# Graph attention in two layers: the second layer's queries in four buffers, its mask rows through a ring of three

**Trace summary.** The page is one execution under the profiler, slowest core; times in us unless marked ns, Lnnn a source line. Parts: engine busy times, 40 slices in busy tenths (PEclk is TensorE's granted clock), DMA queues, the critical chain, the costliest instruction groups (busy, mean ns, idle before and its releaser), DMA issues.

```text
span 5032.8 us, 130841 instructions
## 1 busy us (share of the span) xinstructions
PE 4610.0 (92%) x43788; PEld 2228.4 (44%) x43788; DVE 3457.4 (69%) x7237; ACT 3111.0 (62%) x5769; POOL 3456.3 (69%) x2969
## 2 busy tenths in 40 slices
PE   6699999999999699599999999999999999998998
PEld 3222222222222244155555555555555555555554
DVE  4399999999998433666657557558557467566566
ACT  3455555555555333277777677677677677677775
POOL 2377777767677200188888788788788788788786
PEclk9899999999999899699999999999999999999999
DMA  3244545535542233624324234234324234234233
GB/s 129 80 153 140 150 126 159 150 129 153 148 129 85 87 111 105 187 76 123 112 83 140 83 102 135 88 89 134 97 81 148 86 88 136 84 99 135 83 108 116
DMA packets 424778, 584.56 MB, mean 116 GB/s; under 512 B 45633, under 2 KB 234049, under 8 KB 419073
## 3 DMA queue, kind: packets, MB, share of 16 engines
q1 hardware_dynamic: 418816, 558.72, 36.8%
q0 software_dynamic: 5120, 16.78, 1.2%
q10 hardware_dynamic: 128, 0.13, 0.0%
HBM read 498.66 MB, written 76.82 MB: 114 GB/s over the span
## 4 chain that ended last, share of the span: by engine, by line
POOL 43%; issue 16%; POOLq 1%; PE 0%; DVE 0%; DVEq 0%
POOL d_PL L1316 43%; POOLq L1315 1%; PE d_misc L1598 0%; DVE d_xr L1457 0%; POOLq L1110 0%; PE d_misc L1591 0%; POOLq L1322 0%; DVE d_oN L1450 0%; DVE d_oR L1442 0%; DVE d_oN L1448 0%; DVE d_oC L1434 0%; PE d_acc L1582 0%; DVE d_rd L1440 0%; DVEq L1456 0%; DVEq L1439 0%
## 5 line engine op out<-in xcount | busy, mean ns | idle before, releaser
L1316 POOL TENSOR_TENSOR d_PL<-d_PF,d_PH 128x512 f16<-128x512 f32 x2048 | 2357.8, 1175 | 705.5 <-ACT d_PH L1358 701.0
L1416 DVE CUSTOM_DVE_ANT_0 d_junk<-d_gd,d_MR 128x512 bf16<-128x512 f32 x2112 | 1442.4, 690 | 825.2 <-PE d_gd L1538 742.4
L1354 ACT ACTIVATE d_PF<-d_sc 128x512 f32<-128x512 f32 x2048 | 1231.1, 601 | 841.5 <-PE d_sc L1555 823.5
L748 DVE SCALAR_TENSOR_TENSOR b_P<-b_R,u,b_A 128x512 f32<-128x512 f32 x1792 | 1196.7, 742 | 95.5 <-ACT b_A L651 49.6
L1358 ACT ACTIVATE d_PH<-d_sc 128x512 f16<-128x512 f32 x2048 | 1235.8, 603 | 0.0
L1538 PE MATMUL d_gd<-d_KA,d_QA 128*128 128x512 f16 x2112 | 829.8, 393 | 200.0 <-DMA d_QL<-scratch_ql 140.0
L792 PE MATMUL b_acc<-b_P,V 128*64 128x512 f32 x4096 | 949.8, 603 | 47.0 <-DVE b_P L748 28.6
L1553 PE MATMUL d_sc<-d_QA,d_KA 128*128 128x512 f16 x2048 | 794.2, 388 | 34.9 <-issue 23.8
L1554 PE MATMUL d_sc<-d_QL,d_KB 128*128 128x512 f16 x2048 | 791.9, 387 | 0.0
L1555 PE MATMUL d_sc<-d_MT,d_idm 128*128 128x512 bf16 x2048 | 790.8, 386 | 0.0
L1574 PE MATMUL d_acc<-d_V,d_PH 128*128 128x64 f16 x8192 | 653.3, 195 | 0.0
(11 more groups left out here) (131 smaller groups left out, 3956.5 us busy)
## 6 DMA issues: line engine op xcount, KB each, us to landing
d_stage<-in_adj SPq DMA_DIRECT2D x288, 256.0 KB, 3.3
d_V<-scratch_v SPq DMA_DIRECT2D x131, 520.0 KB, 4.8
b_stage<-in_adjT SPq DMA_DIRECT2D x128, 512.0 KB, 5.0
b_rows<-in_adj SPq DMA_DIRECT2D x112, 512.0 KB, 4.1
d_MT<-scratch_mt SPq DMA_DIRECT2D x35, 1024.0 KB, 6.1
d_KA<-scratch_kh SPq DMA_DIRECT2D x272, 128.0 KB, 3.0
d_KA<-scratch_kl SPq DMA_DIRECT2D x272, 128.0 KB, 3.2
d_KB<-scratch_kh SPq DMA_DIRECT2D x264, 128.0 KB, 3.3
```

What stands on the lines that cost most here:

```text
L748: nc.vector.scalar_tensor_tensor(out=PT[:, m % P_STEPS, h, :], in0=R[:, par, h, :], scalar=T["u"][:, m, h:h + 1], in1=A[m % A_RING][:, :], ...
L1316: eng.tensor_tensor(PL[:, t % H_RING, :], PF[:, t % F_RING, :], PH[:, t % H_RING, :], ALU.subtract).then_inc(s_lowp if by_pool(t) else s_l ...
L1354: nc.scalar.activation(PF[:, t % F_RING, :], sc[t % 2][:, :], ACT.Exp, scale=EXP_SCALE)
L1416: nc.vector.tensor_tensor_reduce(out=junk[:, gi % 2, :], in0=gd[gi % 2][:, :], in1=MR[:, s, c * QB:(c + 1) * QB], scale=1.0, scalar=-3.0e3 ...
```

**Old kernel.**

- time, median of 3 (lowest to highest): 5037.2 us (5032.5 to 5038.3)
- profiled execution: its own time, span: 5034.5 us, 5032.8 us
- busy: TensorE, VectorE, ScalarE, GpSimd: 92%, 69%, 62%, 69%
- first and last key-query score matmul (L1553) start at: 2100.4 us, 5002.5 us
- a step of layer 1 (2902 us over 1024 steps): 2.83 us
- chain that ended last: GpSimd L1316 43%, issue 16%
- GpSimd L1316, low halves: 2048 of 1175 ns
- TensorE's granted clock, mean: 0.963

**Computes.**

```python
# layer 0
h = relu(layernorm(x))
data1 = (h @ W.T + b).reshape(N, 8, 64)
e = leaky(src.T[:, :, None] + trg.T[:, None, :]) + adj[None]      # slope 0.01
x = x + softmax(e) @ data1                                        # per head
# layer 1
h = relu(layernorm(x))
adj1 = maximum(adj, eye(N))
keys, queries, values = h @ Wks, h @ Wqs, h @ Wvs                 # 8 heads of 64
atts = queries @ keys.T / 8 - 1e16 * (1 - adj1)
x = x + sum_over_heads(softmax(atts) @ values @ Wo)
```

**Modification.** The queries of layer 1 get one buffer and one semaphore for each of the four pairs (QA, QL) in place of two by parity. They are loaded in step 12 of a pair, for the pair after the next; before the first block two pairs are loaded. The staging ring of mask rows (S_RING) has three pieces in place of six. The 16-bit identity, an input that was loaded once, is gone, and the scaled identity of the mask matmul is made from the 32-bit one.

```diff
@@ -124,7 +124,6 @@
         @block.sync
         def _(sp):
             sp.dma_start(T["identf"][:, :], DR["identf"]).then_inc(s_w, 16)
-            sp.dma_start(T["identb"][:, :], DR["identb"]).then_inc(s_w, 16)
             sp.dma_start(wT[:, :, :], DR["W0T"].rearrange("(c p) n -> p c n", p=P)).then_inc(s_w, 16)
             sp.dma_start(wn[:, :, :], DR["W0"].rearrange("(c p) n -> p c n", p=P)).then_inc(s_w, 16)
             sp.dma_start(pj[:, :, :], DR["proj"].rearrange("(c p) n -> p c n", p=P)).then_inc(s_w, 16)
@@ -1075,7 +1074,8 @@
     FIRST_G, LAST_G = 2, 28
     CROW_STEP = 30
     MT_LATE = 10
-    S_RING = 6
+    Q_STEP = 12
+    S_RING = 3
     K = D + 1
     O_SCALE = 16.0
     COPY_STEP, NORM_STEP, TURN_STEP, BACK_STEP, WO_STEP, STORE_STEP = LAG, 3, 5, 7, 11, 28
@@ -1120,8 +1120,8 @@
         KA = sb("d_KA", [P, 2, 2, N], F16)
         KB = sb("d_KB", [P, 2, N], F16)
         V = sb("d_V", [P, NT, 2, VK], F16)
-        QA = sb("d_QA", [P, 2, 2, QB], F16)
-        QL = sb("d_QL", [P, 2, 2, QB], F16)
+        QA = sb("d_QA", [P, HP, 2, QB], F16)
+        QL = sb("d_QL", [P, HP, 2, QB], F16)
         MR = sb("d_MR", [P, SUB, N], BF16)
         MT = sb("d_MT", [P, NT, QB], BF16)
         stage = sb("d_stage", [P, S_RING, CW])
@@ -1155,7 +1155,7 @@
         s_set = sem("constants_set")
         s_oNh = sem("normalised_high")
         s_KA = [[sem(f"ka_in{par}{i}") for i in range(GROUPS)] for par in range(2)]
-        s_Q = [sem(f"q_in{i}") for i in range(2)]
+        s_Q = [sem(f"q_in{i}") for i in range(HP)]
         s_KB = [sem(f"kb_in{i}") for i in range(GROUPS)]
         s_V = [sem(f"v_in{i}") for i in range(GROUPS)]
         s_MT = [sem(f"mask_in{i}") for i in range(GROUPS)]
@@ -1192,12 +1192,12 @@
                 sp.dma_start(KA[0:D, par, x, cols], DR["kh"][row:row + D, cols]).then_inc(s_KA[par][i], 16)
                 sp.dma_start(KA[D:P, par, x, cols], DR["kl"][row:row + D, cols]).then_inc(s_KA[par][i], 16)
 
-        def load_q(sp, par, hp, nb):
+        def load_q(sp, hp, nb):
             for x in range(2):
                 row = (2 * hp + x) * D
                 for half in range(2):
-                    sp.dma_start(QA[half * D:(half + 1) * D, par, x, :], DR["qh"][row:row + D, bass.ds(nb * QB, QB)]).then_inc(s_Q[par], 16)
-                sp.dma_start(QL[0:D, par, x, :], DR["ql"][row:row + D, bass.ds(nb * QB, QB)]).then_inc(s_Q[par], 16)
+                    sp.dma_start(QA[half * D:(half + 1) * D, hp, x, :], DR["qh"][row:row + D, bass.ds(nb * QB, QB)]).then_inc(s_Q[hp], 16)
+                sp.dma_start(QL[0:D, hp, x, :], DR["ql"][row:row + D, bass.ds(nb * QB, QB)]).then_inc(s_Q[hp], 16)
 
         def load_kb(sp, hp, i):
             cols = slice(i * PER * P, (i + 1) * PER * P)
@@ -1236,7 +1236,8 @@
             load_diagonals(sp, 0)
             for ci in range(S_RING):
                 load_chunk(sp, 0, ci)
-            load_q(sp, 0, 0, 0)
+            for hp in range(2):
+                load_q(sp, hp, 0)
             for i in range(GROUPS):
                 load_ka(sp, 0, 0, i)
             for ci in range(S_RING, CHUNKS):
@@ -1258,13 +1259,13 @@
 
             def body(nb, first):
                 for hp in range(HP):
-                    nxt, par = (hp + 1) % HP, (hp + 1) % 2
+                    nxt = (hp + 1) % HP
                     for mb in range(NT):
                         step = hp * NT + mb
-                        if mb == 0:
+                        if mb == Q_STEP:
 
                             wait_apart(sp, s_S, nb * TILES + (hp * PAIR + CREDIT), s_passed)
-                            load_q(sp, par, nxt, nb if hp < HP - 1 else (nb + 1) % NB)
+                            load_q(sp, (hp + 2) % HP, nb if hp < HP - 2 else (nb + 1) % NB)
                         if mb % PER == PER - 1:
 
                             sp.wait_ge(s_S, nb * TILES + (hp * PAIR + 2 * (mb + 1) + CREDIT))
@@ -1304,7 +1305,8 @@
             for par in range(2):
                 for i in range(GROUPS):
                     sp.wait_ge(s_KA[par][i], 64 * (2 * NB + 1))
-                sp.wait_ge(s_Q[par], 96 * (2 * NB + 1 - par))
+            for hp in range(HP):
+                sp.wait_ge(s_Q[hp], 96 * (NB + (1 if hp < 2 else 0)))
             for i in range(GROUPS):
                 sp.wait_ge(s_KB[i], 32 * (HP * NB + 1))
                 sp.wait_ge(s_V[i], 16 * (HP * NB + (1 if i < GROUPS - 1 else 0)))
@@ -1370,7 +1372,7 @@
             nc.vector.memset(KB[D:D + 2, :, :], C_ROW).then_inc(s_set, 1)
             nc.vector.memset(shift[D:D + 2, :], P_SHIFT / C_ROW).then_inc(s_set, 1)
             nc.vector.tensor_copy(only[D:D + 2, :], T["identf"][D:D + 2, D:D + 2]).then_inc(s_set, 1)
-            nc.vector.tensor_scalar(idm[:, :], T["identb"][:, :], -MASK_FLOOR, None, ALU.mult).then_inc(s_set, 1)
+            nc.vector.tensor_scalar(idm[:, :], T["identf"][:, :], -MASK_FLOOR, None, ALU.mult).then_inc(s_set, 1)
             dve.wait_ge(s_const, 16 * 2)
             dve.wait_ge(s_set, 7)
             nc.vector.scalar_tensor_tensor(out=woS[:, 1, :, :], in0=xr[:, :, :], scalar=W_SCALE, in1=woS[:, 0, :, :],
@@ -1422,11 +1424,11 @@
                     dve.wait_ge(s_cm, it + 1)
                     nc.vector.tensor_scalar(cmh[:, :, :].rearrange("p s x -> p x s"), cm[:, :, :], -1.0 / C_ROW, None, ALU.mult).then_inc(s_cmh, 1)
 
-            def copy_crows(it, par):
+            def copy_crows(it, hp):
 
                 dve.wait_ge(s_crow, it + 1)
                 for x in range(2):
-                    nc.vector.tensor_scalar(QL[D:D + 2, par, x, :], gd[0][D:D + 2, :], shift[D:D + 2, :], only[D:D + 2, x:x + 1],
+                    nc.vector.tensor_scalar(QL[D:D + 2, hp, x, :], gd[0][D:D + 2, :], shift[D:D + 2, :], only[D:D + 2, x:x + 1],
                                             ALU.add, ALU.mult).then_inc(s_crowc, 1)
 
             def copy_acc(nb, hp):
@@ -1501,7 +1503,7 @@
                                 count = nb * MASK_OPS + (MASK_OPS + 2 + ROW_OPS * row) if hp == HP - 1 and gi % (2 * MC) == 0 else None
                                 guard(nb * HP + (hp + 1), gi, count)
                         if mb == CROW_STEP:
-                            copy_crows(nb * HP + (hp + 1), (hp + 1) % 2)
+                            copy_crows(nb * HP + (hp + 1), (hp + 1) % HP)
                         if step == SETUP_STEP:
                             mask_setup(nb + 1, (nb + 1) % NB)
                         for ci in range(CHUNKS):
@@ -1526,16 +1528,17 @@
             pe.sem_inc(s_used, H_STEPS)
             pe.sem_inc(s_m1w, 1)
 
-            def guard(it, par, gi, count):
+            def guard(it, nxt, gi, count, blk):
+                par = nxt % 2
                 s, x, c = gi // (2 * MC), gi // MC % 2, gi % MC
                 if gi == 0:
-                    pe.wait_ge(s_Q[par], count * 96 + 96)
+                    pe.wait_ge(s_Q[nxt], blk * 96 + 96)
                 if s == 0 and x == 0 and c % (MC // GROUPS) == 0:
                     pe.wait_ge(s_KA[par][c // (MC // GROUPS)], count * 64 + 64)
                 if gi >= 2 or not isinstance(it, int):
 
                     pe.wait_ge(s_gm, it * GUARDS + (gi - 1))
-                nc.tensor.matmul(gd[gi % 2][:, :], QA[:, par, x, s * P:(s + 1) * P], KA[:, par, x, c * QB:(c + 1) * QB],
+                nc.tensor.matmul(gd[gi % 2][:, :], QA[:, nxt, x, s * P:(s + 1) * P], KA[:, par, x, c * QB:(c + 1) * QB],
                                  start=True, stop=True).then_inc(s_G, 1)
 
             def crow(it):
@@ -1550,8 +1553,8 @@
                 par, t = hp % 2, hp * PAIR + 2 * mb + x
                 pe.wait_ge(s_P, nb * TILES + (CREDIT + t - 1))
                 bank = sc[t % 2][:, :]
-                nc.tensor.matmul(bank, KA[:, par, x, mb * P:(mb + 1) * P], QA[:, par, x, :], start=True, stop=False)
-                nc.tensor.matmul(bank, KB[:, x, mb * P:(mb + 1) * P], QL[:, par, x, :], start=False, stop=False)
+                nc.tensor.matmul(bank, KA[:, par, x, mb * P:(mb + 1) * P], QA[:, hp, x, :], start=True, stop=False)
+                nc.tensor.matmul(bank, KB[:, x, mb * P:(mb + 1) * P], QL[:, hp, x, :], start=False, stop=False)
                 nc.tensor.matmul(bank, idm[:, :], MT[:, mb, :], start=False, stop=True).then_inc(s_S, 1)
 
             def products(nb, step):
@@ -1609,7 +1612,7 @@
 
 
             for gi in range(GUARDS):
-                guard(0, 0, gi, 0)
+                guard(0, 0, gi, 0, 0)
             crow(0)
 
             def body(nb, first):
@@ -1618,7 +1621,7 @@
                         step = hp * NT + mb
                         if mb == 0:
                             count = nb * 2 + hp // 2
-                            pe.wait_ge(s_Q[hp % 2], count * 96 + 96)
+                            pe.wait_ge(s_Q[hp], nb * 96 + 96)
                             for i in range(GROUPS):
                                 pe.wait_ge(s_KA[hp % 2][i], count * 64 + 64)
 
@@ -1628,13 +1631,14 @@
                             if hp == 0:
```

(15 more changed lines are left out.)

**Estimate beforehand.** The prediction took TensorE to set layer 1's pace, standing for queries at each head pair's first guard. 140 us of waits plus 48 us of clock, less 35 us for the ring, gave 153 us: 4884 us, between 4835 and 4955 us.

**Effect.** The kernel now needs 3.2% less time.

| | before | changed |
|---|---|---|
| median of 4 runs (lowest to highest) | 5036.1 us (5032.5 to 5038.3) | 4873.9 us (4870.5 to 4880.1) |
| ratio | | 0.968, 95% interval 0.9663 to 0.9697 |
| span of the profiled execution | 5032.8 us | 4871.3 us |
| granted clock, mean | 0.963 | 0.976 |
| first and last key-query score matmul start at | 2100.4 and 5002.5 us | 2108.4 and 4842.0 us |

The kernel is 162 us faster. The 1024 steps of layer 1 take 2734 us, 168 us less.

The account below looks back on a forecast made before the run.

Parts of the forecast that it names:

- this step: Layer 1, first guard matmul of each head pair: all 32 waits for queries go, 32 x 4.4 = 140 us.
- they stand behind the keys: Head-pair boundary: six query loads are issued only when the last pair's scores are done, behind the key loads; 4.4 us each.
- 32 x 1.5 = 48 us: TensorE's clock, 0.62 in the 4 us behind each boundary stall, no longer falls: 48 us come back.
- the sum of 188 us: Layer 1 boundaries: 140 us of query waits and 48 us of clock gained, before what the ring gives back.
- two to four late pieces in a block: Mask ring of three: two to four late pieces per block, 1 to 3 us each; 30 us over eight blocks.
- The step on guard banks: Late mask pieces in layer 1: the two guard banks hide a part of their 1 to 3 us each.
- the term of 35 us: Ring of three: 30 us given back over eight blocks and 5 us at the layer's start.
- two extra query loads of 6 issues: Start of layer 1: these loads cost the start nearly nothing.
- the 5 us: Layer's start: 5 us lost as the first 32 pieces pass through the ring with fewer in flight.
- The rest: The 16-bit identity, loaded once: its removal leaves the path unchanged.
- The other side: Each block's 32 pieces land late, guards wait 1.5 us for most: 336 us against 188, 5185 us; slower 0.05.

**Why the prediction was right, and which of its terms were off.**

**The main cause: queries that came late to the first guard, 32 times.** The kernel before issued a pair's six query loads only after the previous pair's last scores, behind four key and two KB loads on the same queue, and TensorE stood for them at the first guard of each pair, 140.0 us in 32 waits. The change issues them ahead of the need, and no such wait is left; the forecast had this step and its size right. With the lead alone taken back the changed kernel took 5059.5 us instead of 4873.9 and showed 140.8 us of these waits again: the lead is worth 186 us, against the kernel with a ring of three and late queries. The Trainium skill's page "DMA: Bandwidth & Descriptors", in its rules for kernel authors, says to issue a DMA early, compute, and wait for it late. The traces agree: the same loads, issued at another time, are 186 us apart.

**Why late: place in the queue.** The prediction named both that the loads start after the last scores and that they stand behind the keys. The second was what mattered. With two buffers and six pieces as before, and only the queries ahead of the keys, the wait fell from 140.0 to 14.0 us and the kernel took 4857.7 us, 16 us less than the changed one. Place in the queue is not all where the ring is short: with this order and a ring of three the kernel took 4915.8 us, 42 us more than the changed kernel, as twelve loads in one bunch then stood ahead of a mask piece in each block.

**The stall is paid again in clock.** The forecast said that the clock of TensorE, 0.62 in the 4 us behind the stall, would stay up once the stall is gone, and put this at 32 x 1.5 = 48 us. It does stay up. Windows of 5 us from 2110 to 4800 us, each with its length times what its granted clock lacks of 1.00, sum to 78.4 us before, 88.6 us with the lead taken back and 16.4 us in the changed kernel: 62 and 72 us less. So more clock was lost than the one stall that the forecast read had shown. But a part of it falls within waits, where a low clock costs nothing, so waits and clock don't add up: 140.8 + 72 = 213 us is more than the 186 us that the lead brought. In time, 45 us are left of these 186 beside the waits, close to the 48 us of the term, and the sum of 188 us was close too. That these 45 us are all clock is argued and not shown: no run takes the clock apart from the wait. The Trainium skill's page "TensorE: Matmul & The Clock Gate", section on HAM oscillation, describes such kernels: a wait for a DMA in each turn of a loop lets the clock drop each time, and the cost is paid each turn. The trace of the kernel before agrees: windows of 5 us around and behind the end of two such waits show a mean granted clock of 0.66. In windows of 1 us it is 1.00 until 3011 us, while TensorE stands, and 0.50, its lower level of 1.2 GHz, from 3012 to 3015 us, when it works again.

```profile
3010.00:3015.00 5.00, 3.13 (x24) 1.82 (x25) 1.33 (x5) 1.08 (x2) 0.00 (x0) 0.66 0.79 211
3100.00:3105.00 5.00, 4.98 (x37) 2.88 (x38) 3.44 (x8) 1.70 (x4) 1.45 (x1) 0.66 0.68 202
```

**What the ring of three gives back.** The forecast expected two to four late pieces in a block, 1 to 3 us each, and 30 us, beside 5 us at the start of the layer. VectorE waited 33.2 us for pieces in 30 waits, 7.3 us of them in 5 waits at the layer's start, so some three pieces in a block, 1.0 us each: the count was right, the size at its lower end. In the changed kernel with five pieces in place of three (and the low query halves in two buffers in both), 23.9 us are saved, start included: the term of 35 us was too large by 11, if five pieces are as good as six (with five, 4.9 us of waits for pieces are left, all at the start). The ring of three alone in the kernel before cost 26.6 us. The step on guard banks was weak: it expected them to hide a part, but 27.1 us of VectorE's waits made the kernel 26.6 us longer.

**The start of the layer.** The forecast put 5 us there, all of it to the ring, and held that "two extra query loads of 6 issues" would cost nearly nothing. The change adds only one such set, and it cost about as much as the ring, so the 5 us came out right by luck: between the first two guard matmuls and the next two TensorE waited 6.6 us before, 8.9 us with the lead taken back and three pieces, and 11.5 us in the changed kernel. That is 2.3 us for the ring and 2.6 us for the queries, whose six added issues of 0.6 us each stand ahead of all keys and of the fourth piece.

**The rest did nothing.** The ring of three alone took 5059.0 us; with it, four buffers and no 16-bit identity, but no lead, the kernel took 5059.5 us.

**The other side did not come.** The forecast's way to a slower kernel needed nearly all of the 32 pieces of a block to be late by 1.5 us each; some three were, by 1.0 us each.

Together: 186 us from the lead, less the 27 us that the ring of three costs without it, is 159 us. The 3 us that lack to the measured 162 are within the 4 us by which the kernel before differed between these groups of runs (5032.4 and 5036.1 us). 153 us were forecast.

**What to carry to other kernels.**

Before buying buffers for an earlier load, look at what stands ahead of it on its own queue: the loads needed first should be issued first, and here moving six issues brought 175 us at no cost in memory. What the buffers cost must be counted as well: the room came from a ring on the same queue, which gave back 24 us, and half of the new buffers brought nothing: with the low query halves back in two, the kernel took 4869.2 us, and with the room given to the ring 4845.3 us, the fastest of all. How deep a ring has to be did not follow here from the landing time of a piece, some 3 us, alone: the bunch of issues that can stand ahead of a piece, and whether its reader stands idle meanwhile, counted as well.

**What the runs showed of the hardware.**

The same short ring cost 26.6 us in the kernel before, 23.9 us in the changed one (against five pieces) and 58 us where the queries went first. What stood ahead of the pieces differed, and so did what VectorE did meanwhile: with the short ring alone in the kernel before it stood 5.67 us for a guard at the boundary, and no piece was late there. With queries and keys in one bunch of twelve issues (7.6 us of SyncE's time, though each load lands some 3 us after its issue), VectorE waited 61.7 us for pieces, against 33.2 us in the changed kernel, where they went out in two places; 29.7 us of the 61.7 were waits behind that bunch, one in each block. SyncE's own time to issue, 0.55 to 0.6 us for a load of 64 partitions, made the larger part of that delay: 7.6 us of issues ahead of the late piece, and 3.4 us from its own issue to its landing.
